# An early context chunk, tail products side by side, fewer rank products and banks turned by token tile in a perceiver layer

## The chip, the cores and the metric

The kernel runs on one core of one Trainium2 chip. The metric is the time of one execution on the device in microseconds (us); a time before or after is the median over several runs. Beside those runs one execution was profiled. Its instructions carry times counted from the start of its span.

## What the kernel computes

The reference is one perceiver layer in float32, on 512 tokens of width 512, with 8192 context rows of width 512:

```python
x = x + cross_attention(layernorm(x), ctx, ctx)       # 16 heads of 32, the context taken twice as keys and values
x = x + self_attention(layernorm(x))                  # attends over an axis of length 1: out(v(x))
x = x + mixture_of_experts(layernorm(x))
# experts: gate logits x @ W_gate, the best 2 of 8 experts for each token, softmax over the two
for e in range(8):
    h = gelu(x @ W_in[e] + b_in[e], approximate=False)    # 512 -> 2048
    out = out + combine[..., e, None] * (h @ W_out[e] + b_out[e])   # 2048 -> 512
```

In the self attention the sequence axis has length 1, so its softmax is 1 and only the values and the output projection are left.

## The kernel before

Large products are made in three parts: each operand is split into a high part (ScalarE casts it to fp32r) and a low part (VectorE or GpSimd subtracts the high part), and hi x hi, hi x lo and lo x hi are added in PSUM. Small or narrow products stay plain float32. P is 128, ET = QT = 4 (blocks of 128 features, tiles of 128 tokens), D is 32, CAP = 160 (slots of an expert: 128 main ones and a tail of 32), NMC = 4 layers ("mc") of 512 hidden features of an expert, MT = 4 blocks of 128 in each, NX = 8 experts.

The stages run one behind the other, each with its own program for each engine; within a stage the engines meet only through semaphores, and each engine takes its instructions in the order of its program.

1. `project_queries` (L153): layer norm of x, queries, split of the key and value weights, split of context chunk 0. `norm_transpose` (L124) turns the normed tokens with 16 transposes: bank `d` of PSUM collects feature block `d` of all four token tiles, and one increment of `turned` follows the last. ScalarE then copies bank by bank (`xt_hi`), VectorE makes `xt_lo`.
2. `attend_stream` (L256): loops over 16 chunks of 512 context rows. SP loads a chunk (1 MB) when the low part of the one before is made. In its program the 21 zero fills of two scratch tensors (`slots_dram`, `acc_dram`, used only by the experts) stand ahead of this loop. ScalarE splits the chunk (`split`) between the exponentials of the scores, the first two blocks of chunk 1 right behind the first pair of them. TensorE does scores, projections for the next chunk and outputs in turn.
3. `cross_output` (L529), `self_attention` (L622): the latter with `norm_transpose` again.
4. `route` (L711): norm, transposes, gate products, the best two, the mask of chosen experts, then the ranks: how many tokens ahead chose the same expert. The ranks of token tile t are the sum over tiles u up to t of a product with `before` (u = t) or `every` (u < t), and the totals are a fifth such sum. VectorE makes `r.x_lo` ahead of its copy of the ranks.
5. `send_to_experts` (L898): expert 0's tokens are gathered by products, the others by way of scratch in DRAM. Then for each expert e and layer mc (n = 4e + mc):

TensorE's order in a layer is `hidden(e, mc)` (12 main products into `hp[:, 0]`, L1054, then the tail's 32 narrow ones into `hp[:, 1]`, L1059), `output` of the layer before (12 main products into `yp`, L1092, then the tail's into `tp`, L1102), `turn_hidden(e, mc)` (four transposes L1068, then a fifth for the tail, L1071). ScalarE's: high part of the next layer's `wi` (L1143), high part of `wo` (L1147), GELUs of the main part (L1165) and of the tail (L1169). VectorE's: low part of the next `wi` (L1181), copy of `hp[:, 0]` (L1225), copy of `hp[:, 1]` (L1227), then in layer 0 `keep_rows` of the expert before (L1210, L1213), in layer 1 `keep_tail` (L1220), in layer 3 the low part of the next tokens (L1249); then the low part of `wo` (L1204), then high and low parts of the hidden values (L1256, L1258). Both transposing steps wait for their own copy:

```python
pe.wait_ge(pre_ready, 2 * n + 1)
for t in range(MT):
    last = nc.tensor.transpose(ht[:, 0, t * P:(t + 1) * P], pre[:, t * P:(t + 1) * P], ident[:, :])
last.then_inc(h_turned, 1)
pe.wait_ge(pre_ready, 2 * n + 2)
nc.tensor.transpose(ht[:, 1, 0:P], tail_pre[:, :], ident[:, :]).then_inc(h_turned, 1)
```

`keep_rows` waits for the last output tail of the expert before (`y_done`); `join_parts` (L1109) adds up four partial tails by one narrow product, behind the hidden products of layer 1.

Of the kernel before, what the change touches and what calls it, by code (L numbers as in the profile page):

```python
# [26 lines left out]
F32 = mybir.dt.float32  # L27
# [4 lines left out]
ALU = mybir.AluOpType  # L32
# [120 lines left out]
def project_queries(nc, ctx, opened, u, parts, x_dram, c_dram, w_in, b_in, b_cols, x_sb, ident, a):  # L153
# [27 lines left out]
    with opened() as block:  # L181
# [19 lines left out]
        def _(dve):  # L201
# [4 lines left out]
            for d in range(ET):  # L206
                dve.wait_ge(xt_ready, d + 1)
                nc.vector.tensor_tensor(xt_lo[:, d, :], turn[d][:, :], xt_hi[:, d, :].bitcast(F32),
                                        ALU.subtract).then_inc(xt_lo_ready, 1)
# [12 lines left out]
        def _(pe):  # L222
            pe.wait_ge(ident_made, 1)
            norm_transpose(nc, pe, xn, ident, turn, normed, turned)
            pe.wait_ge(xt_ready, ET)
            for g in range(NG):
                for a, (lhs, rhs) in enumerate(((wq_hi, xt_hi), (wq_lo, xt_hi), (wq_hi, xt_lo))):
                    if g == 0 and a == 1:
                        pe.wait_ge(wq_lo_ready, 1)
                    if g == 0 and a == 2:  # L230
                        pe.wait_ge(xt_lo_ready, ET)
# [6 lines left out]
        def _(act):  # L238
# [3 lines left out]
            act.wait_ge(turned, 1)  # L242
            for d in range(ET):
                nc.scalar.activation(xt_hi[:, d, :], turn[d][:, :], ACT.Copy).then_inc(xt_ready, 1)
# [11 lines left out]
def attend_stream(nc, ctx, c_dram, o_acc, p_sum, a, late, late_dram, slots_dram, acc_dram, blanked):  # L256
# [60 lines left out]
    with nc.Block() as block:  # L317
        @block.sync
        def _(sp):
            sp.wait_ge(blank_set, 2)  # L320
# [301 lines left out]
def self_attention(nc, ctx, opened, u, wv, bv, wo, bo, ident, x_sb, prefetch):  # L622
# [20 lines left out]
    with opened() as block:  # L643
# [6 lines left out]
        def _(pe):  # L650
            norm_transpose(nc, pe, xn, ident, turn, normed, turned)
            pe.wait_ge(xt_ready, ET)
            for f in range(ET):
                for a, (lhs, rhs) in enumerate(((wv_hi, xt_hi), (wv_lo, xt_hi), (wv_hi, xt_lo))):
                    if f == 0 and a == 1:
                        pe.wait_ge(wv_lo_ready, 1)
                    if f == 0 and a == 2:
                        pe.wait_ge(xt_lo_ready, ET)
# [15 lines left out]
        def _(act):  # L674
# [3 lines left out]
            act.wait_ge(turned, 1)  # L678
            for d in range(ET):
                nc.scalar.activation(xt_hi[:, d, :], turn[d][:, :], ACT.Copy).then_inc(xt_ready, 1)  # L680
# [5 lines left out]
        def _(dve):  # L686
# [4 lines left out]
            for d in range(ET):  # L691
                dve.wait_ge(xt_ready, d + 1)
                nc.vector.tensor_tensor(xt_lo[:, d, :], turn[d][:, :], xt_hi[:, d, :].bitcast(F32),
                                        ALU.subtract).then_inc(xt_lo_ready, 1)
# [16 lines left out]
def route(nc, ctx, opened, u, w_gate, b_out, ident, x_sb, r, good):  # L711
# [32 lines left out]
    made, gated, link, gap_ready, ratio_ready, masked = map(sem, (  # L744
        "ro_made", "ro_gated", "ro_link", "ro_gap_ready", "ro_ratio_ready", "ro_masked"))
    weights_turned, combine_t_ready, ranked, hi_ready, done = map(sem, (
        "ro_weights_turned", "ro_combine_t_ready", "ro_ranked", "ro_hi_ready", "ro_done"))

    with opened() as block:  # L749
# [6 lines left out]
        def _(pool):  # L756
            for first in (n for n in retired if n - 1 not in retired):
# [3 lines left out]
                           allow_small_or_imprecise_dtypes=True).then_inc(made, 1)  # L761
            pool.wait_ge(made, 1)
# [12 lines left out]
                           channel_multiplier=1).then_inc(r.numbered, 1)  # L775

        @block.tensor
        def _(pe):
            norm_transpose(nc, pe, xn, ident, turn, normed, turned)
            pe.wait_ge(small, 32)  # L780
            pe.wait_ge(xt_ready, ET)
            for t in range(QT):
                for d in range(ET):
# [3 lines left out]
            pe.wait_ge(made, 3)  # L787
            pe.wait_ge(masked, 1)
# [14 lines left out]
        def _(act):  # L803
            norm_scalar(nc, act, var, root, var_ready, root_ready)
            act.wait_ge(turned, 1)
            for d in range(ET):
                nc.scalar.activation(xt[:, d, :], turn[d][:, :], ACT.Copy).then_inc(xt_ready, 1)
# [7 lines left out]
        def _(dve):  # L815
# [20 lines left out]
            nc.vector.tensor_tensor(r.mask[:, :, :], first[:, :, :], second[:, :, :], ALU.add).then_inc(masked, 1)  # L836
# [15 lines left out]
            dve.wait_ge(hi_ready, 1)  # L852
            nc.vector.tensor_tensor(r.x_lo[:, :, :], xn[:, :, :], r.x_hi[:, :, :].bitcast(F32), ALU.subtract).then_inc(done, 1)
# [44 lines left out]
def send_to_experts(nc, ctx, opened, w_in, b_in, w_out, ident, x_sb, out_dram, r, inputs, slots_dram, acc_dram, sent, meta_loaded, landed,  # L898
# [51 lines left out]
    with opened() as block:  # L950
# [67 lines left out]
        def _(pe):  # L1018
# [26 lines left out]
            def hidden(e, mc):  # L1045
                n, b = NMC * e + mc, mc % 2
                pe.wait_ge(wi_lo_ready, n + 1)
                if mc == 0:
                    pe.wait_ge(xg_hi_ready, e + 1)
                    pe.wait_ge(xg_lo_ready, e + 1)  # L1050
                    pe.wait_ge(xt_ready, e + 1)
# [4 lines left out]
                last.then_inc(h_done, 1)  # L1056
                for d in range(ET):
# [15 lines left out]
            def output(e, mc, ends=False):  # L1073
# [7 lines left out]
                if mc == NMC - 1 and ends:  # L1081
                    tail_output(e, mc, b).then_inc(tail_done, 1)
                    main_output(mc, b).then_inc(y_done, 1)
                    join_parts(e)
                else:
                    main_output(mc, b)
                    tail_output(e, mc, b).then_inc(y_done, 1)

            def main_output(mc, b):
# [7 lines left out]
            def tail_output(e, mc, b):  # L1097
# [13 lines left out]
            def expert(e, last):  # L1111
                first = isinstance(e, int) and e == 0
                hidden(e, 0)
                if first:
                    output_biases()
                    pe.wait_ge(joins_made, 1)
                else:
                    output(e - 1, NMC - 1)
# [4 lines left out]
                output(e, 0)  # L1123
                turn_hidden(e, 1)
                hidden(e, 2)
                output(e, 1)
# [4 lines left out]
                output(e, 2)  # L1131
# [4 lines left out]
            output(NX - 1, NMC - 1, True)  # L1136
# [1050 lines left out]
```

## Time and profile before

| | |
|---|---|
| median of 3 runs | 1315.26 us (1313.79 to 1315.26) |
| the profiled execution | 1308.91 us, span 1307.2 us |
| TensorE busy | 1238.4 us, 95% of the span |
| VectorE busy | 971.2 us, 74% |
| ScalarE busy | 825.1 us, 63% |
| GpSimd busy | 147.1 us, 11% |
| mean granted TensorE clock | 0.971 of full |

The span begins at the first instruction and ends with the last; the execution's own time is 1.7 us longer. PE is TensorE's matmuls, PEld its weight loads, DVE VectorE, ACT ScalarE, POOL GpSimd, SPq the issuing queue of SyncE. A busy share is an average over all stages. The first query stage ends at about 30 us, the stream at about 899, routing at 988, and the experts fill the rest.

### The profile page before, as it was taken

How to read it: one execution, taken by the hardware profiler on the slowest of the kernel's cores; microseconds unless marked ns; L12 is line 12 of the kernel's file. 1: busy time of each engine (PE TensorE's matmuls, PEld its weight loads, DVE VectorE, ACT ScalarE, POOL GpSimd, SP SyncE). 2: the span in 40 equal slices, each digit the busy share in tenths (PEclk: the TensorE clock that was granted, in tenths of full speed). 3: DMA queues.
4: the chain of work that ended last, by engine and by line, in shares of the span. 5: the costliest groups of instructions: out<-in, count | busy, mean ns of one | idle time of the engine just before them, and what ended most of it. 6: DMA issues, size and time to landing. Idle time of an engine off the chain costs nothing. (4 is left out here: it accounts for less than half of the span.)

```text
span 1307.2 us, 22711 instructions
## 1 busy us (share of the span) xinstructions
PE 1238.4 (95%) x9306; PEld 727.0 (56%) x9306; DVE 971.2 (74%) x852; ACT 825.1 (63%) x1085; POOL 147.1 (11%) x118
## 2 busy tenths in 40 slices
PE   5799999999999999999999999997768999999997
PEld 4555555555555555555555555552557666666664
DVE  6277777777777777777777777787745788787885
ACT  4476767777677777676776767665212665666663
POOL 0110101001011010110100101000002022221212
PEclk9899999999999999999999999999875999999999
DMA  4611011010010110101101000012602777877761
GB/s 166 189 34 33 2 33 33 1 33 8 27 33 2 33 33 1 33 1 33 33 1 33 5 30 1 1 29 85 243 18 85 267 254 250 246 246 244 242 202 57
DMA packets 56380, 107.91 MB, mean 83 GB/s; under 512 B 5875, under 2 KB 6003, under 8 KB 56273
## 3 DMA queue, kind: packets, MB, share of 16 engines
q1 hardware_dynamic: 53568, 101.55, 23.7%
q0 software_dynamic: 2720, 5.09, 1.7%
q8 instruction: 65, 1.06, 0.3%
q14 instruction: 27, 0.21, 0.1%
HBM read 95.57 MB, written 12.14 MB: 82 GB/s over the span
## 5 line engine op out<-in xcount | busy, mean ns | idle before, releaser
L498 DVE TENSOR_TENSOR p_sum<-p_sum,as_p 128x2048 f32<-128x2048 f32 x252 | 577.2, 2291 | 190.3 <-ACT as_p L465 189.5
L465 ACT ACTIVATE as_p<-as_s 128x1024 f32<-128x1024 f32 x512 | 496.1, 1022 | 122.9 <-PE as_s L394 122.8
L409 PE MATMUL as_o<-as_p,as_v 128*32 128x512 f32 x2048 | 247.1, 599 | 1.6 <-DVE o_acc L506 1.4
L346 POOL TENSOR_TENSOR as_c_lo<-as_c,as_c_hi 128x512 fp32r<-128x512 f32 x60 | 78.6, 1311 | 693.1 <-ACT as_c_hi L457 693.1
L394 PEld LDWEIGHTS as_s<-as_q_hi,as_k_hi 32*128 32x128 f32 x1024 | 49.4, 182 | 164.6 <-issue 152.1
L394 PE MATMUL as_s<-as_q_hi,as_k_hi 32*128 32x512 f32 x1024 | 129.6, 495 | 9.6 <-ACT as_p L465 8.8
L409 PEld LDWEIGHTS as_o<-as_p,as_v 128*32 128x32 f32 x2048 | 53.0, 109 | 125.0 <-issue 121.0
L394 PE MATMUL as_s<-as_q_lo,as_k_hi 32*128 32x512 f32 x1024 | 104.2, 392 | 0.0
L394 PE MATMUL as_s<-as_q_hi,as_k_lo 32*128 32x512 f32 x1024 | 104.0, 391 | 0.0
L1165 ACT ACTIVATE se_h<-se_ht,se_b_cur 128x128 f32<-128x128 f32 x128 | 36.5, 369 | 99.1 <-PE se_ht L1068 99.1
L1181 DVE TENSOR_TENSOR se_wi_lo<-ei_wi,se_wi_hi 128x2048 fp32r<-128x2048 f32 x32 | 73.3, 2291 | 30.9 <-ACT se_wi_hi L1143 30.9
L449 ACT ACTIVATE as_k_hi<-as_proj,as_bk 128x512 fp32r<-128x512 f32 x63 | 43.3, 687 | 59.8 <-PE as_proj L375 59.8
L446 ACT ACTIVATE as_v<-as_proj 128x512 f32<-128x512 f32 x62 | 37.1, 599 | 67.6 <-PE as_proj L375 67.6
L375 PE MATMUL as_proj<-as_w_hi,as_c_hi 128*128 128x512 f32 x248 | 75.4, 426 | 1.8 <-PEq L181 1.8
L375 PE MATMUL as_proj<-as_c_hi,as_w_hi 128*128 128x512 f32 x252 | 74.9, 419 | 0.0
L1204 DVE TENSOR_TENSOR se_wo_lo<-ei_wo,se_wo_hi 128x2048 fp32r<-128x2048 f32 x32 | 73.0, 2282 | 0.9
L375 PE MATMUL as_proj<-as_w_hi,as_c_lo 128*128 128x512 f32 x248 | 69.6, 403 | 0.0
L375 PE MATMUL as_proj<-as_c_hi,as_w_lo 128*128 128x512 f32 x252 | 68.9, 395 | 0.0
L375 PE MATMUL as_proj<-as_w_lo,as_c_hi 128*128 128x512 f32 x248 | 68.7, 399 | 0.0
L375 PE MATMUL as_proj<-as_c_lo,as_w_hi 128*128 128x512 f32 x252 | 68.5, 393 | 0.0
L1143 ACT ACTIVATE se_wi_hi<-ei_wi 128x2048 fp32r<-128x2048 f32 x32 | 62.8, 1962 | 0.3 <-PEq L749 0.3
L1147 ACT ACTIVATE se_wo_hi<-ei_wo 128x2048 fp32r<-128x2048 f32 x32 | 62.4, 1950 | 0.0
(250 smaller groups left out, 1609.9 us busy)
## 6 DMA issues: line engine op xcount, KB each, us to landing
ei_wi<-w_in SPq DMA_DIRECT2D x32, 1024.0 KB, 6.7
ei_wo<-w_out SPq DMA_DIRECT2D x32, 1024.0 KB, 5.5
as_c<-ctx_t SPq DMA_DIRECT2D x16, 1024.0 KB, 5.3
slots_scratch<-as_zeros SPq DMA_DIRECT2D x10, 256.0 KB, 3.9
acc_scratch<-as_zeros SPq DMA_DIRECT2D x10, 256.0 KB, 3.9
pq_w<-xw_in SPq DMA_DIRECT2D x1, 2048.0 KB, 12.1
se_tokens<-slots_scratch SPq DMA_DIRECT2D x7, 256.0 KB, 5.4
x_sb<-x SPq DMA_DIRECT2D x4, 256.0 KB, 3.5
```

Source lines behind the costliest of these rows:

```text
L346: nc.gpsimd.tensor_tensor(c_lo[b][:, d, :], c[:, d, :], c_hi[b][:, d, :].bitcast(F32), ALU.subtract).then_inc(c_lo_ready, 1)
L375: last = nc.tensor.matmul(bank, left, right, start=(part == 0 and d == 0), stop=(part == 2 and d == ET - 1))
L394: last = nc.tensor.matmul(s[r][:, j % 2 * NQ:(j % 2 + 1) * NQ], keys[rows, g, t * P:(t + 1) * P], queries[rows, g, :], start=(part == 0), ...
L409: last = nc.tensor.matmul(o[j * D:(j + 1) * D, :], v[b][:, t, feats], p[step % PR][:, j * NQ:(j + 1) * NQ], start=(t == 0), stop=(t == KT ...
L446: nc.scalar.activation(v[b][:, i, :], bank, ACT.Copy).then_inc(v_ready, 1)
L449: nc.scalar.activation(k_hi[:, i, :], bank, ACT.Identity, bias=bk[:, i:i + 1]).then_inc(k_hi_ready, 1)
L465: nc.scalar.activation(p[step % PR][:, pair * 2 * NQ:(pair + 1) * 2 * NQ], s[r][:, :], ACT.Exp, scale=SCALE).then_inc(p_ready[step % PR], 1)
L498: nc.vector.tensor_tensor(sums, sums, p[step % PR][:, :], ALU.add).then_inc(p_summed[step % PR], 1)
L1143: nc.scalar.activation(wi_hi[mc % 2][:, :, :], wi[mc][:, :, :], ACT.Copy).then_inc(wi_hi_ready, 1)
L1147: nc.scalar.activation(wo_hi[mc % 2][:, :, :], wo[mc][:, :, :], ACT.Copy).then_inc(wo_hi_ready, 1)
L1181: nc.vector.tensor_tensor(wi_lo[mc % 2][:, :, :], wi[mc][:, :, :], wi_hi[mc % 2][:, :, :].bitcast(F32), ALU.subtract).then_inc(wi_lo_ready, 1)
L1204: nc.vector.tensor_tensor(wo_lo[b][:, :, :], wo[mc][:, :, :], wo_hi[b][:, :, :].bitcast(F32), ALU.subtract).then_inc(wo_lo_ready, 1)
```

## The change

- SP issues the load of chunk 1 ahead of the zero fills; the loop starts with chunk 2.
- `norm_transpose` gives each token tile a bank of its own and increments `turned` for each tile; the copies and subtractions behind it go by token tile, in all three stages that use it.
- The rank products: `r.mask` gets a fifth tile of zeros, and one product for each distance ("ahead") covers all tiles at once, with fewer columns each time.
- `r.x_lo` is made on GpSimd, in four instructions.
- In the experts the hidden products' tail is taken out of `hidden` and put between the main and tail output products of the layer before. VectorE's copy of it (`keep_hidden_tail`) comes behind the low part of `wo`. ScalarE copies the next expert's tail tokens (`xt`) later.

```diff
@@ norm_transpose
-            last = nc.tensor.transpose(banks[d][:, t * P:(t + 1) * P], xn[:, t, d * P:(d + 1) * P],
+            last = nc.tensor.transpose(banks[t][:, d * P:(d + 1) * P], xn[:, t, d * P:(d + 1) * P],
                                        ident[:, :])
-    last.then_inc(turned, 1)
+        last.then_inc(turned, 1)
+def of_tile(xt, t):
+    return xt[:, :, t * P:(t + 1) * P]
+def turned_tile(banks, t):
+    return banks[t][:, :].rearrange("p (d n) -> p d n", n=P)
@@ project_queries, self_attention; route without xt_lo
-            act.wait_ge(turned, 1)
-            for d in range(ET):
-                nc.scalar.activation(xt_hi[:, d, :], turn[d][:, :], ACT.Copy).then_inc(xt_ready, 1)
+            for t in range(QT):
+                act.wait_ge(turned, t + 1)
+                nc.scalar.activation(of_tile(xt_hi, t), turned_tile(turn, t), ACT.Copy).then_inc(xt_ready, 1)
@@ attend_stream, sync
+            load_chunk(1)
             sp.wait_ge(blank_set, 2)
...
-            with sp.Fori(1, NCH) as m:
-                sp.wait_ge(c_lo_ready, ET * m)
-                sp.dma_start(c[:, :, :], c_dram.rearrange("(t p) n -> p t n", p=P)[:, :, bass.ds(m * CH, CH)]).then_inc(c_loaded, 16)
+            with sp.Fori(2, NCH) as m:
+                load_chunk(m)
@@ route, gpsimd
+            nc.gpsimd.memset(r.mask[:, QT, :], 0.0).then_inc(unmasked, 1)
...
+            for t in range(QT):
+                pool.wait_ge(hi_ready, 1)
+                nc.gpsimd.tensor_tensor(r.x_lo[:, t, :], xn[:, t, :], r.x_hi[:, t, :].bitcast(F32), ALU.subtract).then_inc(lo_ready, 1)
@@ route, tensor
-            pe.wait_ge(xt_ready, ET)
             for t in range(QT):
+                pe.wait_ge(xt_ready, t + 1)
                 for d in range(ET):
...
-            for t in range(QT + 1):
-                for u in range(min(t + 1, QT)):
-                    last = nc.tensor.matmul(ranks[:, t * NX:(t + 1) * NX], (before if u == t else every)[:, :],
-                                            r.mask[:, u, :], start=(u == 0), stop=(u == min(t, QT - 1)))
+            for ahead in range(QT + 1):
+                last = nc.tensor.matmul(ranks[:, ahead * NX:(QT + 1) * NX], (every if ahead else before)[:, :],
+                                        r.mask[:, 0:QT + 1 - ahead, :].rearrange("p t e -> p (t e)"),
+                                        start=(ahead == 0), stop=(ahead == QT))
@@ route, vector
-            dve.wait_ge(hi_ready, 1)
-            nc.vector.tensor_tensor(r.x_lo[:, :, :], xn[:, :, :], r.x_hi[:, :, :].bitcast(F32), ALU.subtract).then_inc(done, 1)
@@ send_to_experts, tensor
                 last.then_inc(h_done, 1)
+            def hidden_tail(e, mc):
+                if mc == 0:
+                    pe.wait_ge(xt_ready, e + 1)
                 for d in range(ET):
                     for j in range(MT):
...
+            def outputs_of(e, mc, behind):
+                main_output(e, mc)
+                hidden_tail(*behind)
+                tail_output(e, mc).then_inc(y_done, 1)
...
-                output(e, 0)
+                outputs_of(e, 0, (e, 1))
                 turn_hidden(e, 1)
@@ send_to_experts, scalar, layer 3
-                        nc.scalar.activation(xt[:, :, :], turn[:, :, P:CAP], ACT.Copy).then_inc(xt_ready, 1)
                         nc.scalar.activation(xg_hi[:, :, :], turn[:, :, 0:CAP], ACT.Copy).then_inc(xg_hi_ready, 1)
                     wait_reuse(act, y_done, n - 1)
                     split_out(e, mc)
+                    if mc == NMC - 1 and not last:
+                        act.wait_ge(h_done, 2 * (n + 1))
+                        act.wait_ge(xg_lo_ready, e + 2)
+                        nc.scalar.activation(xt[:, :, :], turn[:, :, P:CAP], ACT.Copy).then_inc(xt_ready, 1)
@@ send_to_experts, vector
                 nc.vector.tensor_copy(pre[:, :], hp[:, 0, :]).then_inc(pre_ready, 1)
+
+            def keep_hidden_tail(n):
                 dve.wait_ge(h_done, 2 * n + 2)
                 nc.vector.tensor_copy(tail_pre[:, :], hp[:, 1, 0:P]).then_inc(pre_ready, 1)
...
                     wait_reuse(dve, y_done, n - 1)
                     split_out(n, mc)
+                    keep_hidden_tail(n)
                     for t in range(0, MT, 2):
```

For the last layer of all, TensorE makes the tail's output first and then the main one, before and after the change alike.

## Rows read from the trace of the kernel before

**Rows 1.** Timeline, start of the stream: start, duration, engine, line, operation, [idle before, releaser].

```profile
44.57 0.96 SPq L328 DMA_DIRECT2D as_c<-ctx_t  x1
53.95 1.15 ACT L457 ACTIVATE as_c_hi<-as_c 128x512 fp32r<-128x512 f32 x2 [5.08 <-DMA as_c<-ctx_t]
56.15 0.80 PE L394 MATMUL as_s<-as_q_hi,as_k_hi 32*128 32x512 f32 x4 [7.11 <-ACT as_p L465]
```

**Rows 2.** Windows: stretch, length, busy time (instructions) of each engine, PEclk, DMA.

```profile
17.40:20.60 3.20, 3.20 (x9) 2.52 (x8) 3.20 (x4) 2.94 (x4) 0.00 (x0) 0.50 0.01 6
907.00:924.00 17.00, 14.07 (x33) 6.00 (x32) 15.43 (x22) 0.80 (x2) 0.00 (x0) 1.00 0.00 0
56.00:61.00 5.00, 4.85 (x20) 3.49 (x21) 3.55 (x2) 2.86 (x4) 1.15 (x1) 0.50 0.00 0
968.00:1013.50 45.50, 36.63 (x169) 29.83 (x168) 20.70 (x65) 15.29 (x22) 9.39 (x8) 0.58 0.20 65
```

**Rows 3.** Timeline, first product behind the turned tokens in project_queries.

```profile
15.79 1.21 PE L233 MATMUL pq_proj<-pq_xt_hi,pq_wq_hi 128*128 128x512 f32 x4 [2.15 <-ACT pq_xt_hi L244]
```

**Rows 4.** Timeline of routing, and the page's group of GpSimd subtractions in the stream.

```profile
971.41 5.47 PE L784 MATMUL ro_gate<-ro_wg,ro_xt 128*128 128x8 f32 x32 [2.25 <-ACT ro_xt L807]
...
980.13 0.56 PE L792 MATMUL ro_ranks<-ff_mask,ro_before 128*128 128x8 f32 x2 [3.25 <-DVE ff_mask L836]
...
986.09 0.56 PE L795 MATMUL ro_ranks<-good,ro_every 128*128 128x1 f32 x2
...
L346 POOL TENSOR_TENSOR as_c_lo<-as_c,as_c_hi 128x512 fp32r<-128x512 f32 x60 | 78.6, 1311 | 693.1 <-ACT as_c_hi L457 693.1
```

**Rows 5.** Timeline of TensorE in layer 2 of expert 0, and two later starts.

```profile
1019.82 0.65 PE L1068 MATMUL se_ht<-ident,se_pre 128*128 128x128 f32 x4
...
1020.34 1.18 PE L1054 MATMUL se_hp<-se_wi_hi,se_xg_hi 128*128 128x512 f32 x4
...
1023.31 1.08 PE L1059 MATMUL se_hp<-ei_wi,se_xt 128*32 128x128 f32 x32
...
1024.32 0.50 PE L1092 MATMUL se_yp<-se_wo_hi,se_h_hi 128*128 128x512 f32 x1
...
1027.27 1.07 PE L1102 MATMUL se_tp<-ei_wo,se_h 128*32 128x512 f32 x8
...
1028.26 0.66 PE L1068 MATMUL se_ht<-ident,se_pre 128*128 128x128 f32 x4
...
1033.71 0.50 PE L1092 MATMUL se_yp<-se_wo_hi,se_h_hi 128*128 128x512 f32 x1
...
1064.76 0.66 PE L1068 MATMUL se_ht<-ident,se_pre 128*128 128x128 f32 x4
```

**Rows 6.** Timeline of VectorE in the same layer.

```profile
1024.20 2.29 DVE L1181 TENSOR_TENSOR se_wi_lo<-ei_wi,se_wi_hi 128x2048 fp32r<-128x2048 f32 x1 [1.47 <-ACT se_wi_hi L1143]
...
1026.40 0.69 DVE L1225 COPY se_pre<-se_hp 128x512 f32<-128x512 f32 x1
...
1027.01 0.28 DVE L1227 COPY se_tail_pre<-se_hp 128x128 f32<-128x128 f32 x1
```

**Rows 7.** Timeline, first layer of expert 1 and the start of its second.

```profile
1046.32 0.69 DVE L1210 COPY se_parts<-se_tp 128x512 f32<-128x512 f32 x1 [1.20 <-PE se_tp L1102]
...
1046.59 0.27 PE L1071 MATMUL se_ht<-ident,se_tail_pre 128*128 128x128 f32 x1
...
1049.59 1.08 PE L1059 MATMUL se_hp<-ei_wi,se_xt 128*32 128x128 f32 x32
1049.79 0.29 DVE L1256 CAST se_h_hi<-se_h 128x256 fp32r<-128x256 f32 x1
...
1050.48 1.02 PE L1109 MATMUL se_tp<-se_parts,se_joins 128*32 128x512 f32 x2
```

**Rows 8.** Timeline, first layer of expert 0.

```profile
1009.84 0.23 PEld L1071 LDWEIGHTS se_ht<-ident,se_tail_pre 128*128 128x128 f32 x1
...
1011.64 2.29 DVE L1204 TENSOR_TENSOR se_wo_lo<-ei_wo,se_wo_hi 128x2048 fp32r<-128x2048 f32 x1
```

More of the change, by code:

```diff
@@ L677, in _ @@
             nc.scalar.activation(wo_hi[:, :, :], wo[:, :, :], ACT.Copy).then_inc(w_hi_ready, 1)
-            act.wait_ge(turned, 1)
-            for d in range(ET):
-                nc.scalar.activation(xt_hi[:, d, :], turn[d][:, :], ACT.Copy).then_inc(xt_ready, 1)
+            for t in range(QT):
+                act.wait_ge(turned, t + 1)
+                nc.scalar.activation(of_tile(xt_hi, t), turned_tile(turn, t), ACT.Copy).then_inc(xt_ready, 1)
             for f in range(ET):
@@ L690, in _ @@
                                     ALU.subtract).then_inc(wv_lo_ready, 1)
-            for d in range(ET):
-                dve.wait_ge(xt_ready, d + 1)
-                nc.vector.tensor_tensor(xt_lo[:, d, :], turn[d][:, :], xt_hi[:, d, :].bitcast(F32),
+            for t in range(QT):
+                dve.wait_ge(xt_ready, t + 1)
+                nc.vector.tensor_tensor(of_tile(xt_lo, t), turned_tile(turn, t), of_tile(xt_hi, t).bitcast(F32),
                                         ALU.subtract).then_inc(xt_lo_ready, 1)
@@ L743, in route @@
         "ro_var_ready", "ro_root_ready", "ro_small", "ro_chain", "ro_normed", "ro_turned", "ro_xt_ready"))
[L744 to L747, printed above, removed]
+    made, gated, link, gap_ready, ratio_ready, masked, unmasked = map(sem, (
+        "ro_made", "ro_gated", "ro_link", "ro_gap_ready", "ro_ratio_ready", "ro_masked", "ro_unmasked"))
+    weights_turned, combine_t_ready, ranked, hi_ready, lo_ready, done = map(sem, (
+        "ro_weights_turned", "ro_combine_t_ready", "ro_ranked", "ro_hi_ready", "ro_lo_ready", "ro_done"))
     with opened() as block:
@@ L775, in _ @@
                            channel_multiplier=1).then_inc(r.numbered, 1)
+            for t in range(QT):
+                pool.wait_ge(hi_ready, 1)
+                nc.gpsimd.tensor_tensor(r.x_lo[:, t, :], xn[:, t, :], r.x_hi[:, t, :].bitcast(F32), ALU.subtract).then_inc(lo_ready, 1)
         @block.tensor
@@ L804, in _ @@
             norm_scalar(nc, act, var, root, var_ready, root_ready)
-            act.wait_ge(turned, 1)
-            for d in range(ET):
-                nc.scalar.activation(xt[:, d, :], turn[d][:, :], ACT.Copy).then_inc(xt_ready, 1)
+            for t in range(QT):
+                act.wait_ge(turned, t + 1)
+                nc.scalar.activation(of_tile(xt, t), turned_tile(turn, t), ACT.Copy).then_inc(xt_ready, 1)
             nc.scalar.activation(r.x_hi[:, :, :], xn[:, :, :], ACT.Copy).then_inc(hi_ready, 1)
@@ L835, in _ @@
             dve.wait_ge(link, 2 + 4 * QT)
-            nc.vector.tensor_tensor(r.mask[:, :, :], first[:, :, :], second[:, :, :], ALU.add).then_inc(masked, 1)
+            nc.vector.tensor_tensor(r.mask[:, 0:QT, :], first[:, :, :], second[:, :, :], ALU.add).then_inc(masked, 1)
             dve.wait_ge(ratio_ready, 1)
@@ L1050, in hidden @@
                     pe.wait_ge(xg_lo_ready, e + 1)
-                    pe.wait_ge(xt_ready, e + 1)
+                    if isinstance(e, int) and e == 0:
+                        pe.wait_ge(xt_ready, 1)
                 for a, (lhs, rhs) in enumerate(((xg_hi, wi_hi), (xg_hi, wi_lo), (xg_lo, wi_hi))):
@@ L1071, in turn_hidden, with last_outputs, main_output @@
                 nc.tensor.transpose(ht[:, 1, 0:P], tail_pre[:, :], ident[:, :]).then_inc(h_turned, 1)
-            def output(e, mc, ends=False):
+            def outputs_of(e, mc, behind):
+                main_output(e, mc)
+                hidden_tail(*behind)
+                tail_output(e, mc).then_inc(y_done, 1)
+            def last_outputs(e, mc):
+                tail_output(e, mc).then_inc(tail_done, 1)
+                main_output(e, mc).then_inc(y_done, 1)
+                join_parts(e)
+            def main_output(e, mc):
                 n, b = NMC * e + mc, mc % 2
@@ L1080, in output @@
                     wait_reuse(pe, y_ready, e)
[L1081 to L1089, printed above, removed]
                 for m in range(MT):
@@ L1116, in expert @@
                     pe.wait_ge(joins_made, 1)
+                    hidden_tail(e, 0)
                 else:
-                    output(e - 1, NMC - 1)
+                    outputs_of(e - 1, NMC - 1, (e, 0))
                 turn_hidden(e, 0)
@@ L1122, in expert @@
                     join_parts(e - 1)
-                output(e, 0)
+                outputs_of(e, 0, (e, 1))
                 turn_hidden(e, 1)
                 hidden(e, 2)
-                output(e, 1)
+                outputs_of(e, 1, (e, 2))
                 turn_hidden(e, 2)
@@ L1130, in expert @@
                     turn_tokens(e + 1)
-                output(e, 2)
+                outputs_of(e, 2, (e, 3))
                 turn_hidden(e, 3)
@@ L1135, in _ @@
             rolled(pe, NX, expert)
-            output(NX - 1, NMC - 1, True)
+            last_outputs(NX - 1, NMC - 1)
         @block.scalar
```

22 lines of the change are left out of this document (13 added, 9 removed).

## The prediction

> **What bounds the kernel now.** I first read the page's chain of waits: it runs nearly all on TensorE (PE), and through the attention stream and the experts PE is busy in every slice. So a step is worth time only where PE waits, or where PE's own work shrinks. Then I went through the timeline at each place that the diff touches. The reader should see four things. In the stream PE waits once, for context chunk 1 [rows 1]. In the two norm-and-transpose stages before a projection, and in routing, PE waits for ScalarE (ACT) copies [rows 3, 4]. In the experts PE goes without a break from layer to layer [rows 5]. And VectorE (DVE) there has little room: at an expert's first layer it is behind PE [rows 7]. Times are sums against the profiled execution (1308.91 us, span 1307.2, so 1.7 lies outside); the median of the three runs is 1315.26, and I add the same difference to it. Changes under 0.2% (2.6 us) can't be told from none here.
>
> **Chunk 1 ahead of the zero fills.** The load is issued at 44.57, behind 21 fills that SP issues; ACT then waits 5.08 us for it and PE 7.11 [rows 1]. Its semaphore has long been reached when the stage opens, so in front of the fills it goes out at about 30.4 and would have landed some 10 us before ACT wants it. What is queued behind it are the fills, a few us later, which nothing reads before the experts. Gain: 5.08 directly. After the wait PE runs at 1.2 GHz, 4.85 us busy from 56 to 61 [rows 2]; at 2.4 GHz that is 2.4 less. But PE still idles 7.11 - 5.08 = 2.0 us, and an idle of 2.15 us before the first projection was followed by half clock from 17.4 to 20.6 us [rows 2, 3]. So between 5.1 and 7.5; I take **-6.3**.
>
> **Turned banks by token tile.** Before, ACT starts its four copies when all 16 transposes are done, and PE waits 2.15 us; self-attention shows the same 2.15, routing 2.25 [rows 3, 4]. With a bank per token tile three copies run beside the transposes and only the last (about 0.5) stays: up to 1.6 each. In the first stage ACT still makes the high part of the weights when the first tiles are turned, and DVE's low parts gate the third product; bounds 0 and 1.6, I take **-0.8**. In self-attention nothing else gates: **-1.6** (up to 3.2 if a stretch of half clock goes with it). In routing the gate products of tile 0 need only tile 0's copy: **-2.1** of 2.25.
>
> **Rank products.** 28 issues of TensorE stand between 980.13 and 986.09 [rows 4]: 0.213 us each. The change needs 5 products, 10 issues: 2.1 instead of 6.0, **-3.8**, taking 8 to 40 columns as equally dear; PE is the path here, since DVE waits for the ranks. The low part of x leaves DVE, where after this it would have ended later than the ranks, for GpSimd: 4 x 1.311 = 5.2 us by the nearest row [rows 4], begun when ACT has split x (about 2 us after the last copy) and so done about 5 us before the stage ends. Nothing is queued behind it; with that cover gone it would cost what exceeds it. At worst it delays the stage by 1.
>
> The Trainium skill ("SBUF — State Buffer", "SBUF: two separate sides") speaks against this move: a VectorE instruction with two SBUF inputs and a GpSimd one that reads SBUF lock each other out for a whole instruction. By that rule one of routing's small DVE steps waits for at most one such subtraction, and the sum would be 1.3 higher.
>
> These parts give -6.3 - 0.8 - 1.6 - 2.1 - 3.8 = **-14.6**, with bounds -11 and -18.4.
>
> **Tails side by side: what PE gains.** A layer of an expert before [rows 5]: turn the hidden layer 0.52 (1019.82 to 1020.34), main hidden products 2.97, hidden tail 1.01, main output 2.95, output tail 0.99; together 8.44. Tails use a quarter of the array's columns, and each change of shape costs. Four products take 1.18 and the first of them 0.50, so the spacing is 0.227 and twelve take 2.73: changing to the tail's shape costs about 0.23. Followed by another tail-shaped product the hidden tail takes 0.89 (1049.59 to 1050.48 [rows 7]) instead of 1.01. New layer: 0.52 + 2.74 + 2.95 + 0.89 + 1.00 = 8.10, a gain of 0.35, or 11 us over 32 layers if PE stayed the bound.
>
> **What it costs.** keep_hidden_tail now stands behind split_out on DVE, and turn_hidden still waits for both copies: PE's fifth transpose waits for the tail's copy, and behind it on PE stand the next layer's products. That copy now waits for the 2.20 us low part of wo, and at an expert's first layer for keep_rows too.
>
> First layer [rows 7]: keep_rows starts at 1046.32, 1.2 behind the previous output tail, and the instruction behind the low part of wo starts at 1049.79. There the tail's copy would now stand: 0.28 and 0.07 to PE give 1050.14, while the fifth transpose ran at 1046.59. **A hold of 3.6 us.**
>
> Other layers [rows 5, 6]: from the first transpose (1019.82) over ACT's GELUs and its high part of wi to DVE's low part of wi (1024.20) 4.38, that subtraction 2.20, the main copy 0.61, low part of wo 2.20, tail's copy 0.35: 9.74. PE comes back to its fifth transpose after 8.10 + 0.4 = 8.5, so it is held 1.2. After a hold the next layer is spared: the main GELUs are done already, and the loop from one fifth transpose to the next is 8.46. So in a round: 3.6 in layer 0, none in 1, 1.2 in 2, 0.2 in 3 (where DVE also makes the low part of the tokens).
>
> A round (R to R) before: 1064.76 - 1028.26 = 36.5. After: 4 x 8.10 = 32.4, the holds 5.0, turning the next tokens 0.95 (1028.26 to 1033.71, against 4.50 in a layer without) and join_parts 0.9, which now changes shape by itself (1.02 is its row [rows 7]): 39.3. The old waits for the tail's rows and low parts vanish in it. **+2.8 a round**, 7 rounds, and 0.5 for the layers left over: **+20.1**.
>
> First expert: the low part of wo starts at 1011.64 [rows 8], about 1.0 earlier with the tail behind the bias products; 2.20 and 0.35 later the fifth transpose can run, at 1013.2 instead of 1009.84. That is 3.4, less what the side-by-side tails return, more if the next products stay at half clock: between 1 and 4, I take **+2.5**. The last layers keep their order: 0.
>
> **The clock.** An idle of 2.15 us was followed by granted 0.50, one of 2.9 us (in 907 to 924, before plain f32 products) was not [rows 2]. A hold of 3.6 before fp32r products is nearest the first. A stretch as long as the one after the 2.15 (at least 3.2 us) loses 1.6 of PE's work, and PE has no slack in layer 1. Bounds 0 and two such stretches, 3.2, a round. I take 1.2, since part of a stretch may fall into the hold itself, seven times: **+8.4**.
>
> **Sum:** -14.6 + 20.1 + 2.5 + 8.4 = **+16.4**: 1325.3 for a profiled execution, **1331.7** as a median.
>
> **Rivals.**
> - *The holds come, the clock stays at 2.4 GHz.* For it: the idle of 2.9 us. Sum +8, less where the early gains reach their bounds: 1323. Chance 0.22.
> - *Each hold costs two stretches of half clock.* For it: after the wait for chunk 1 half clock held through 56 to 61 [rows 2]. 7 x 3.2 in place of 8.4: +30, 1346. Chance 0.08.
> - *The clock stays up all along (other side).* Routing to the second layer runs at a mean 0.58, with PE busy 36.6 us [rows 2]. If shorter idles let PE keep 2.4 GHz there, up to 14 us more go; with no clock loss at the holds that is -6: 1309. It decides faster once more than 10.6 of those 14 are won. Against it: PE was busy 80% of those 45.5 us and the clock stayed low. Chance 0.06.
> - *The holds are absorbed,* the change does what it says: -14.6 - 11 = -26, 1289. Only if DVE's split were far ahead of PE; at the first layer it is behind. Chance 0.05.
> - *The early load brings nothing,* chunk 1 still late because of the fills beside it: +23, 1338. One transfer of 1 MB has over 18 us. Chance 0.04.
>
> The forecast keeps 0.55. **Range** 1319 to 1342: below, the holds without clock loss and the best early gains (-18.4 + 20.1 + 1 = +3); above, a loss of 2.4 a round and the weak ends. **Chances:** faster 0.09, within 0.2% 0.05, slower 0.86.
>
> **What would show it.** PE's wait before the first scores with chunk 1 falls from 7.1 to about 2; products behind the copies start 1.5 to 2 us sooner; rank products in 2.1; routing's end 6 us nearer its start. In the experts: L1068 to the fifth transpose about 4 us apart at each first layer, waiting for the tail's copy; rounds of 39 to 41; GELUs of tails late. It is wrong if rounds are 36 or shorter, or if the granted clock there stays 1.00 throughout (then the size is).

## The result: 1.7% slower

The changed kernel takes 1335.39 us (median of four runs, 1334.57 to 1336.11) against 1314.53 for the kernel before on the same chip; the ratio is 1.017, 95% interval 1.0151 to 1.0189 (a ratio is the measured one with its interval and not exactly the quotient of the two medians, here 1.016). By the medians that is 20.9 us; 16.4 were forecast, and 1331.7 in all. The profiled execution of the changed kernel has a span of 1333.2 against 1307.2. Both move from one execution to the next, the kernel before by 8 us (1306.5 to 1314.9 in twenty runs), so what is read from one trace is taken from stretches and compared over several traces below. Among the executions of the experiments one of e7 took 2947.8 us; nothing here explains it, and e7's median is the same without it.

**The profile after, ahead of the experts.** Timeline, in the columns of the rows before; first the lines that answer to [rows 1, 3], then those that answer to [rows 4].

```profile
14.57 1.21 PE L243 MATMUL pq_proj<-pq_xt_hi,pq_wq_hi 128*128 128x512 f32 x4 [0.69 <-ACT pq_xt_hi L254]
27.91 0.38 SPq L332 DMA_DIRECT2D as_c<-ctx_t  x1
...
46.30 1.14 ACT L471 ACTIVATE as_c_hi<-as_c 128x512 fp32r<-128x512 f32 x2
48.50 0.63 PE L408 MATMUL as_s<-as_q_hi,as_k_hi 32*128 32x512 f32 x4 [1.92 <-ACT as_p L479]
...
961.61 6.83 PE L802 MATMUL ro_gate<-ro_wg,ro_xt 128*128 128x8 f32 x32
964.34 4.58 POOL L793 TENSOR_TENSOR ff_x_lo<-ff_row,ff_x_hi 128x512 fp32r<-128x512 f32 x4 [9.07 <-ACT ff_x_hi L826]
971.69 0.62 PE L809 MATMUL ro_ranks<-ff_mask,ro_before 128*128 128x40 f32 x2 [3.25 <-DVE ff_mask L854]
973.82 0.56 PE L813 MATMUL ro_ranks<-good,ro_every 128*128 128x1 f32 x2
985.74 2.04 PE L1071 MATMUL se_hp<-se_wi_hi,se_xg_hi 128*128 128x512 f32 x4 [1.20 <-DVE se_xt L1313]
```

ACT no longer waits for chunk 1, and PE's wait before its scores is 1.92 instead of 7.11. The copies of the turned tokens cost 0.69 instead of 2.15; in routing the gate products follow without a wait. The ranks begin at 971.69 and end 2.13 later, not 5.96. GpSimd is done with the low part of x at 968.9, ahead of them. The first hidden product of expert 0 starts at 985.74 instead of 998.02: 12.3 us are won up to here.

**In the experts.** PE around the first layer of expert 2, with VectorE's instructions that it waits for; these answer to [rows 5, 7]. A layer is counted from one fifth transpose to the next, and a hold is PE's idle time ahead of a fifth transpose.

```profile
1069.89 0.28 PE L1092 MATMUL se_ht<-ident,se_tail_pre 128*128 128x128 f32 x1
1070.53 0.70 PE L1071 MATMUL se_hp<-se_wi_hi,se_xg_hi 128*128 128x512 f32 x2 [0.37 <-issue]
...
1076.21 1.08 PE L1080 MATMUL se_hp<-ei_wi,se_xt 128*32 128x128 f32 x32
...
1078.08 0.65 PE L1089 MATMUL se_ht<-ident,se_pre 128*128 128x128 f32 x4
1078.30 0.69 DVE L1237 COPY se_parts<-se_tp 128x512 f32<-128x512 f32 x1 [1.62 <-PE se_tp L1125]
1078.91 0.74 DVE L1240 TENSOR_SCALAR se_y<-se_yp,se_meta 128x512 f32<-128x512 f32 x1
1079.57 2.28 DVE L1231 TENSOR_TENSOR se_wo_lo<-ei_wo,se_wo_hi 128x2048 fp32r<-128x2048 f32 x1
1081.77 0.28 DVE L1256 COPY se_tail_pre<-se_hp 128x128 f32<-128x128 f32 x1
1082.11 0.33 PE L1092 MATMUL se_ht<-ident,se_tail_pre 128*128 128x128 f32 x1 [3.38 <-DVE se_tail_pre L1256]
```

The hidden tail has its products at 1077.3, but VectorE copies them only at 1081.77: ahead of that copy stand the old expert's two rows (1.27, and those wait 1.62 for PE's own tail output) and the low part of wo (2.20). PE's fifth transpose, and all that is queued behind it, waits 3.38 us. The view of waits, PE in the experts (in total, times, longest), has little else:

```profile
PE se_ht L1092 <- DVE se_tail_pre L1256: 33.7, 16, 3.4
PE se_hp L1071 <- issue: 2.0, 5, 0.5
```

Windows behind this hold (columns as in [rows 2]):

```profile
1082.00:1083.00 1.00, 0.89 (x4) 0.75 (x5) 0.88 (x4) 0.53 (x4) 1.00 (x1) 0.98 1.04 387
1083.00:1086.00 3.00, 3.00 (x9) 2.31 (x8) 1.30 (x2) 3.00 (x4) 0.38 (x1) 0.50 1.07 298
1086.00:1087.00 1.00, 1.00 (x4) 0.47 (x3) 1.00 (x1) 0.90 (x1) 0.00 (x0) 0.81 0.05 6
```

The granted clock is 0.50, so 1.2 GHz, for about 3.4 us, in which PE is never idle: 1.7 us of its work lost. Each of the seven holds has such a stretch; the one at 1206.77 has one of 6.8 us, and it and the one at 1165.40 lie in stretches that begin 0.9 and 0.5 us before the hold ends. A round, from the fifth transpose of one first layer to that of the next expert, is (1290.57 - 1040.58) / 6 = 41.7 us; before it was 36.5 [rows 5].

```profile
1040.58 0.33 PE L1092 MATMUL se_ht<-ident,se_tail_pre 128*128 128x128 f32 x1 [3.39 <-DVE se_tail_pre L1256]
...
1290.57 0.33 PE L1092 MATMUL se_ht<-ident,se_tail_pre 128*128 128x128 f32 x1 [3.29 <-DVE se_tail_pre L1256]
```

### The profile page after: what moved, and what is told of

It is laid out like the page before. It is cut to its first block and busy times, and to the rows that moved or that the text cites. A ratio compares the mean times of both kernels' runs of the same rounds, so it can differ in the third digit from the quotient of the medians.

```text
span 1333.2 us, 22686 instructions
## 1 busy us (share of the span) xinstructions
PE 1244.4 (93%) x9288; PEld 735.9 (55%) x9288; DVE 967.8 (73%) x851; ACT 829.2 (62%) x1085; POOL 153.6 (12%) x123
```

## The experiments

Ratios are to the kernel before, run beside each on the same chip (1311.0 us; 1309.2 for e8, 1310.9 for e10). Beside the changed kernel it took 1314.5, so a difference in us between the first row and another carries up to some 5 us of that; the rounds are free of it. "Round" is read as above, over six rounds. Line numbers are each kernel's own.

| kernel | us | ratio, 95% | round |
|---|---|---|---|
| changed kernel | 1335.4 | 1.017, 1.0151 to 1.0189 | 41.7 |
| e1 copy first | 1305.0 | 0.9946, 0.9925 to 0.9967 | 37.7 |
| e2 late copy alone | 1368.6 | 1.0437, 1.0411 to 1.0464 | 44.2 |
| e3 experts as before | 1297.5 | 0.9883, 0.9851 to 0.9915 | 36.5 |
| e4 rows behind, copy ahead | 1284.1 | 0.9792, 0.9767 to 0.9816 | 34.7 |
| e5 chunk alone | 1304.1 | 0.9950, 0.9931 to 0.9969 | |
| e6 banks alone | 1304.8 | 0.9954, 0.9938 to 0.9971 | |
| e7 ranks alone | 1307.1 | 0.9970, 0.9954 to 0.9987 | |
| e8 filled hold | 1321.7 | 1.0093, 1.0073 to 1.0112 | 40.0 |
| e9 as e3, rows behind | 1290.4 | 0.9839, 0.9819 to 0.9859 | 35.6 |
| e10 rows behind, copy late | 1300.0 | 0.9916, 0.9894 to 0.9938 | 37.0 |

**e1: the tail's copy directly behind the main copy.**

```diff
                     keep_hidden(n)
+                    keep_hidden_tail(n)
...
                     split_out(n, mc)
-                    keep_hidden_tail(n)
```

> The changed kernel with the tail's copy put back directly behind the main copy on DVE, in front of keep_rows and of the low part of wo; TensorE's new order stays. If the copy's place makes the holds (my theory), the waits of L1092 for the tail's copy, 33.7 us in all, are gone, with them the half clock after each, and a round falls from 41.6 us to about 37.4: the low part of wo now waits for a tail that TensorE makes later, so it isn't back at 36.5. The time falls by 7 x 4.2 = 29 us, to about 1305. If TensorE's new order itself costs the time (rival), the rounds stay above 40 and the time above 1325.

30 us faster than the changed kernel (28 of them by the rounds, 7 x 4.0), and no hold: PE never waits for this copy after the first expert. The place of one copy of 0.28 us, in this order of VectorE's other work, decides the sign. But the round is 37.7, longer than before, since other waits took its place. The view of waits in e1:

```profile
PE se_yp L1114 <- DVE se_h_lo L1288: 8.9, 13, 0.9
PE se_tp L1125 <- DVE se_tail_y L1247: 8.1, 7, 1.2
```

VectorE itself now stands at the tail's copy until PE has made the tail, and the old expert's rows are late behind it.

**e2: the kernel before with the copy late, nothing else.**

```diff
+            def keep_hidden_tail(n):
                 dve.wait_ge(h_done, 2 * n + 2)
...
                     split_out(n, mc)
+                    keep_hidden_tail(n)
```

> The kernel before with one edit: the tail's copy stands behind the low part of wo on DVE. If the copy's place makes the holds, the fifth transpose is held 3.4 to 3.6 us at each expert's first layer also in TensorE's old order, a round is 40.9 us at full clock and about 42.5 with one stretch of half clock, and the time rises by 7 x 6 = 42 us, to about 1355. If TensorE's order is the cause, the copy has over 1 us of slack and the time stays within 5 us of the kernel before.

The direction holds, the size doesn't: 57.5 us slower where 42 were expected. Holds of 0.6, 0.8 and 3.4 come in three of four layers. Much of the rest is clock; windows behind one of its holds of 3.4:

```profile
1144.00:1145.00 1.00, 0.00 (x0) 0.00 (x0) 1.00 (x1) 0.00 (x0) 0.81 (x1) 0.96 0.96 340
1145.00:1151.00 6.00, 5.13 (x13) 3.92 (x13) 4.04 (x7) 4.42 (x6) 2.15 (x1) 0.50 0.63 152
1151.00:1152.00 1.00, 1.00 (x18) 0.59 (x20) 0.82 (x2) 0.00 (x0) 0.00 (x0) 0.63 0.00 0
```

Half clock for 6.8 us instead of 3.4, at a hold of the same length; so at six of e2's seven. This is what my rival "two stretches of half clock" priced at 3.2 a round (5.9 us of PE's time at half clock lose 2.9); it came true, in another kernel than the one it was made for.

**e3: the changed kernel with the experts of before.**

```diff
-                outputs_of(e, 0, (e, 1))
+                output(e, 0)
```

(and so on: the whole of `send_to_experts` as before)

> The changed kernel with the experts' stage of the kernel before: what the early chunk, the turned banks and the rank products bring. The changed kernel's first hidden product of expert 0 starts 12.3 us earlier than before (985.74 against 998.02), so by either theory of the experts this one is 12 to 15 us faster than the kernel before, about 1302; if the early stages' gain is given back by the clock or a later wait, it is less than 8.

13.5 us faster than the kernel before (15.3 by the ratio): the three early parts are worth what they were priced at, and all of the loss is in the experts. The rounds are 36.5 again.

**e4: the tail's copy ahead of the low part of wo, the old expert's rows last.**

```diff
-                    elif mc == 0:
-                        keep_rows(e - 1, e)
...
+                    keep_hidden_tail(n)
                     wait_reuse(dve, y_done, n - 1)
                     split_out(n, mc)
-                    keep_hidden_tail(n)
+                    if mc == 0 and not first:
+                        keep_rows(e - 1, e)
```

> The changed kernel with another order on DVE alone: tail's copy, low part of wo, and in layer 0 keep_rows last of the three; TensorE's order stays side by side. By my theory, worked out from the rows of the kernel before, no fifth transpose is held more than 1 us, PE is the bound in most layers, and a round is 34.6 to 35.5 us: 7 us less than in the changed kernel and 1 to 1.9 less than before, so the time is 1285 to 1294. If the side-by-side order gains nothing by itself, the round is 36.5 or more and the time 1302 or more.

The fastest of all, 27 us below the kernel before and 51 below the changed one. PE's view of waits has two left: one ahead of expert 0's first hidden product (the second line), and one behind the last fifth transpose of all (the first line, at 1268.58), where the order is that of before. In the rounds between it waits for nothing. A round is 1.8 us shorter than before.

```profile
PE se_tp L1125 <- ACT se_h L1196: 1.8, 1, 1.8
PE se_hp L1071 <- DVE se_xt L1313: 1.2, 1, 1.2
```

**e9: how much of that is the tails side by side?** e3 with the rows behind `split_out`.

```diff
-                    elif mc == 0:
-                        keep_rows(e - 1, e)
...
                     split_out(n, mc)
+                    if mc == 0 and not first:
+                        keep_rows(e - 1, e)
```

> The changed kernel with the experts' products in the order of the kernel before (tails not side by side, tail copy behind the main copy) and one edit on VectorE: keep_rows behind split_out at an expert's first layer. With keep_rows ahead of it this order took 1297.5 (rounds of 36.5 us, 0.7 of them PE's wait for the old tail's rows in layer 1); with side by side tails and keep_rows behind it took 1284.1 (rounds of 34.7, no wait). If the gain is that of the tails standing side by side: 1290 to 1293, since only the wait of 0.7 a round goes (rounds of 35.5 to 35.8), and about 7 us remain for the side by side order. If all of it is VectorE's order: 1284 and rounds of 34.7 here too.

1290.4: placing the rows gives 7.1 us in the old order of products, and the side-by-side order 6.3 more (e4 against e9). A layer without other work in it is 8.11 instead of 8.45. The two runs were made on different chips; the rounds, 34.7 against 35.6, say the same.

**e10: the rows behind, the copy still late.**

```diff
-                    elif mc == 0:
-                        keep_rows(e - 1, e)
...
                     keep_hidden_tail(n)
+                    if mc == 0 and not first:
+                        keep_rows(e - 1, e)
```

> The changed kernel with one edit on VectorE: at an expert's first layer keep_rows goes behind keep_hidden_tail; the tail's copy stays behind split_out. By my step the hold of 3.4 in layer 0 is keep_rows (1.35) and the low part of wo (2.2) together, so here about 1.0 is left of it, no longer than the holds of layers 2 and 3, and no half clock follows: rounds of about 37 instead of 41.6, and 1335.4 less 7 x 4.6 gives 1303. Rival (the low part of wo alone makes the hold, or the clock falls behind a hold of 2 us too): a hold over 2 stays in layer 0 with half clock behind it, rounds of 39 to 40, 1317 to 1324.

1300.0 where 1303 was expected, 35 us faster than the changed kernel. Behind the first expert's first hold of 2.1 these are left, in layers 2 and 0:

```profile
PE se_ht L1092 <- DVE se_tail_pre L1256: 10.5, 15, 1.0
```

None of them is followed by half clock: layer 1 takes 9.36 instead of 10.9. So the hold of 3.4 needed keep_rows and the low part of wo together. In layer 0 it is 0.2 to 0.75 here, some 2.9 shorter: the 1.27 of the rows and the 1.62 that VectorE waits ahead of them. Alone, the late copy costs 37.0 - 34.7 = 2.3 a round.

**e8: the hold filled with work.** Added products that nothing reads, at the first layer of experts 1 to 7.

```diff
                 last.then_inc(h_turned, 1)
+                if mc == 0 and not (isinstance(e, int) and e == 0):
+                    for t in range(12):
+                        nc.tensor.matmul(ht[:, 1, P:MC], xg_hi[:, t % ET, 0:P], wi_hi[0][:, t % ET, P:MC], start=True, stop=True)
                 pe.wait_ge(pre_ready, 2 * n + 2)
```

> The changed kernel with work added: at the first layer of experts 1 to 7, between the fourth and the fifth transpose, TensorE makes twelve products of 384 columns (about 2 us) into a part of the bank that nothing reads. They fill the hold and move nothing else, so the fifth transpose still waits for the tail's copy and starts at the same time after it. If the idle before the next products is what takes the clock down (my step), the stretch of half clock behind each hold goes: layer 1 takes about 9.1 instead of 10.9 us, rounds fall from 41.6 to about 39.8, and the kernel gets 12 to 13 us faster than the changed kernel, 1322 to 1323, though it does more. Rival (the clock falls for another reason, the plain f32 products of the tails side by side, or the transfers beside it): half clock stays, and the time is that of the changed kernel, 1335, or a little more.

1321.7, as the step said: 13.7 us faster than the changed kernel (7 x 1.7 = 12 by the rounds) with 84 products more. Timeline, then the window behind it, where the clock is now full:

```profile
1074.10 2.36 PE L1093 MATMUL se_ht<-se_wi_hi,se_xg_hi 128*128 128x384 f32 x12
1077.72 0.33 PE L1095 MATMUL se_ht<-ident,se_tail_pre 128*128 128x128 f32 x1 [1.26 <-DVE se_tail_pre L1259]
```

```profile
1078.00:1082.00 4.00, 4.00 (x16) 2.35 (x15) 2.28 (x4) 3.92 (x6) 0.99 (x1) 1.00 0.97 288
```

The layer with the hold is as long as in the changed kernel (12.2), the one behind it 9.4 instead of 10.9. So the half clock comes from PE's idle time, not from the kind of products or the transfers beside it.

**e5, e6, e7: the early parts, each alone in the kernel before.**

```diff
+            load_chunk(1)
             sp.wait_ge(blank_set, 2)
```

> The kernel before with one edit, the load of context chunk 1 issued ahead of the zero fills. My step: 6.3 us faster, and with the half clock that the trace of the changed kernel still shows behind the shorter idle, 5 to 7.5 us faster (ratio 0.994 to 0.996); PE's wait before the first scores of chunk 1 falls from 7.1 to about 2. Rival (the early load brings nothing, chunk 1 is late because of the fills beside it, and the 8.6 us that the stream ended earlier came from the banks): within 1 us of the kernel before.

```diff
-            last = nc.tensor.transpose(banks[d][:, t * P:(t + 1) * P], xn[:, t, d * P:(d + 1) * P],
+            last = nc.tensor.transpose(banks[t][:, d * P:(d + 1) * P], xn[:, t, d * P:(d + 1) * P],
```

> The kernel before with one edit, the turned banks by token tile in all three stages. My step: 0.8 + 1.6 + 2.1 = 4.5 us faster; by the trace of the changed kernel up to 2 in the first stage, 1.6 in self-attention and only about 0.8 in routing, where the gate products then ran at a lower clock: 3.5 to 5 faster (ratio 0.996 to 0.9975). Rival (the waits move: what PE gains at the copies it loses again to the clock): under 2.6 us, not told from the kernel before. In the trace: PE's wait for the copies 0.69 instead of 2.15, and the gate products of routing either 5.5 us long (clock kept) or 6.8.

```diff
+            for ahead in range(QT + 1):
+                last = nc.tensor.matmul(ranks[:, ahead * NX:(QT + 1) * NX], (every if ahead else before)[:, :],
```

> The kernel before with one edit, the ranks by 5 products instead of 14, with the low part of x on GpSimd. My step: 3.8 us faster (ratio 0.997), the rank products in 2.1 us instead of 6.0. Rival (DVE or GpSimd become the path: the mask's sums or the low part of x end later than the old products would): 0 to 2 us faster, and a new wait of PE or DVE behind line 809's products.

By their ratios 6.6, 6.0 and 3.9 us faster, each to within 2 to 2.5. The sum, 16.5, and e3's 15.3 stand beside my 14.6. In e6 what is won in the first stage is for the most part lost again at once, since chunk 1 was not loaded earlier there:

```profile
53.36 1.15 ACT L467 ACTIVATE as_c_hi<-as_c 128x512 fp32r<-128x512 f32 x2 [7.07 <-DMA as_c<-ctx_t]
55.56 0.80 PE L404 MATMUL as_s<-as_q_hi,as_k_hi 32*128 32x512 f32 x4 [9.11 <-ACT as_p L475]
```

The first scores of the stream start 2.6 earlier than before (41.61 instead of 44.17) and PE's wait at chunk 1 grows by 2.0 [rows 1]. How much of the 2.6 is the banks' is open: in e5, with the old banks, they start at 40.74, since no stretch of half clock fell into its first 40 us. In e7 the ranks take 2.12 and the stretch from their start to expert 0 falls from 17.89 to 14.05, by 3.84. There GpSimd's subtractions ran beside the first of VectorE's small steps, and the wait ahead of the ranks was 3.49 instead of 3.25; in the changed kernel, where they were over by then, it was 3.25. The rows of e7, then the one of before:

```profile
973.97 4.58 POOL L779 TENSOR_TENSOR ff_x_lo<-ff_row,ff_x_hi 128x512 fp32r<-128x512 f32 x4 [10.53 <-ACT ff_x_hi L812]
978.16 0.40 DVE L828 TENSOR_TENSOR ro_gap<-ro_sorted 128x4 f32<-128x4 f32 x1
980.99 0.62 PE L795 MATMUL ro_ranks<-ff_mask,ro_before 128*128 128x40 f32 x2 [3.49 <-DVE ff_mask L840]
...
977.55 0.17 DVE L824 TENSOR_TENSOR ro_gap<-ro_sorted 128x4 f32<-128x4 f32 x1
```

One VectorE instruction, with two inputs from SBUF, took 0.40 instead of 0.17 and ended at 978.57, when GpSimd's last subtraction ended (978.55); that is the 0.24, seen once, in this one trace. The four steps with one input just ahead of it, beside the same subtractions, were as long as before (0.37 together). The Trainium skill ("SBUF — State Buffer", "SBUF: two separate sides") says that a VectorE instruction with two SBUF inputs and a GpSimd one that reads SBUF lock each other out of a shared port for a whole instruction; this trace agrees. The 1.3 that the prediction gave as the most that such a lock could cost became 0.24 in e7 and nothing in the change as made.

## Why the prediction was right, and where it was off

In the profiled executions:

| step | forecast | trace |
|---|---|---|
| up to expert 0's first hidden product | -14.6 | -12.3 |
| first expert | +2.5 | +2.1 |
| from its second layer's fifth transpose, 30 layers | +28.5 | +36.5 |
| end | 0 | -0.3 |
| sum | +16.4 | +26.0 |

**Chunk 1** was right in mechanism and size: issued at 27.91 and landed long before it was wanted, PE's wait 1.92 (2.0 forecast), 5.2 gained at the wait, 6.6 in e5. The transfer had 5.9 us to landing, and ACT took it up 18 us behind its issue. My rival that the load brings nothing is out.

**Banks:** the copies behave as told in all three stages (0.69, 0.69 and no wait). In the first stage the wait is 1.5 shorter (0.8 forecast), but how much stays can't be read: from the first transpose of the tokens to the first scores took 29.6 to 31.5 us in the eight traces with the new banks, and 34.2, 34.2, 35.4 and 31.0 in those with the old. In routing the wait of 2.25 went, but the gate products took 6.83 instead of 5.47 at a lower clock, so 0.9 stayed of 2.1 in this trace; the lower clock is not the banks' doing, for e5, with the old banks, has the wait of 2.25 and products of 6.97 behind it. In self-attention 0.4 of 1.6 stayed in the changed kernel's trace (from its transposes to those of routing 34.8 instead of 35.2), and about 3 in those of e1, e8, e9 and e10 (32.2 to 32.4); in e1 and e8 the clock from 925 to 945 was 1.00 and 0.97, in the changed kernel 0.81. e6 gives 6.0 for all three, within its uncertainty of my 4.5.

**Ranks and the low part of x** were right: 2.13 for the products, 3.84 in the stretch, no delay by GpSimd.

**-12.3 instead of -14.6.** The missing 2.3 is mostly one row: `co_total`, which no edit touches, took 5.34 instead of 3.64 behind the same idle of 2.87. It took 5.34 in eight of the nine traces with the early chunk or the new banks, and 3.64 in the ninth (e1) and in the three without either; whether the change makes the longer one likelier, twelve traces can't tell. Expert 0's first hidden product starts between 981.5 and 986.1 in the seven traces of kernels with all three early parts (mean 984.4), and at 998.0 and 999.2 in the two with the code of before up to there (mean 998.6): -14.2, near the forecast.

**Holds.** The step that decided the sign was right: the tail's copy at the end of VectorE's two large steps, 3.38 at the first layer (3.6 forecast), 1.0 in layer 2 (1.2), 2.06 in the first expert, and PE's layer of 8.10, for which e4 shows 8.11. But layer 0 took 12.2 where 11.7 was forecast, although its hold was shorter. The excess stands ahead of the hold: the next hidden product started 0.64 behind the fifth transpose, with 0.37 of "issue", where it had been 0.03. It shows in the layer where the loop jumps back, only in kernels with the late copy (the changed one, e2, e8, e10; in before, e1, e3, e4 and e9 the product starts 0.03 behind the transpose), and not in every round (0.28 in the sixth). I take it that the jump is normally hidden in the queue ahead of a product and lies open when the instruction before it has just waited. That was not tried by itself and is not shown: in the changed kernel's layer 3 the tail's copy ended 0.1 us ahead of the fifth transpose, and PE was not idle before it. The cause stays open. The size is 0.5 to 0.6 a round, which my sum lacked.

**Clock.** The step was right that a hold of 3.4 before fp32r products takes the clock down, and e8 shows that the idle does it. The term was too small: I took 1.2 of PE's work for each, on the ground that part of the stretch would fall into the hold. In five of the seven none did (in expert 2 it ran from 1083.0 on and lost 1.7), and layer 1 took 10.6 to 10.9, once 12.0 (mean 11.0), where it takes 9.37 at full clock (e4, e10). That is 1.6. The row that the step rested on was itself one of two outcomes: the idle of 2.15 ahead of the first projection, followed by 0.50 from 17.4 to 20.6 in the kernel before [rows 2, 3] and likewise in e7, was followed by 1.00 over the same stretch in e2 and e5. The idles of 3.3 to 3.4 had half clock in 14 of 14 (seven in the changed kernel, seven in e2).

**A small term too small:** layer 1 with `join_parts` takes 9.37 in e4, not 8.10 + 0.9. So a round had 0.5 more in layer 0, 0.4 more clock and 0.4 more for the join, and 0.1 less elsewhere: 1.2, seven times some 8.

So the mechanism was right and the experts' sum 8 us too small, while 1331.7 came near 1335.4 partly by luck: I carried the 6.35 us between the profiled execution of before and its median over to the kernel after, and the two profiled executions did not stand the same way to their medians (before's was a quick one, after's is 0.5 under its median). Of the rivals, "the holds come, the clock stays" is out by the windows and "absorbed" by the rounds. "The clock stays up all along" is out by the stretch from routing to the second layer, whose mean clock is 0.54 where it was 0.58 [rows 2]:

```profile
956.00:1001.50 45.50, 34.68 (x156) 28.60 (x157) 23.07 (x79) 16.07 (x23) 15.12 (x12) 0.54 0.16 51
```

## What to carry over

Where two engines hand a small piece back and forth in a tight loop, price its place in the queue, not its length: a copy of 0.28 us behind 3.5 us of other work cost 30 us, and moved ahead, with the old expert's rows behind, the same change gains 27. Look at each instruction ahead of it for a wait on the engine that will wait for it; here VectorE first waited 1.62 for PE's tail output, and all of that went into the hold. An idle of 3.4 us on PE cost its own length and then 1.6 to 2.9 us of work at half clock, 5 us or more; e10, with shorter holds in two layers and full clock, lost 2.3 a round in all. A gain ahead of a late transfer only lengthens the wait for it, so such edits are measured together too.

## What the runs showed of the hardware

- The same hold can cost twice: 3.38 us idle went with 3.4 us at 1.2 GHz in the changed kernel, 3.37 with 6.8 us in e2, and in one round of the changed kernel with the longer stretch too (layer 1 took 12.0, like those of e2).
- The same idle can cost or not: 2.87 us ahead of `co_total` was followed by products of 3.64 us in all in four traces (before, e1, e2, e7) and 5.34 in eight. In e1, with the same code up to there as the changed kernel, it was 3.64. The Trainium skill ("TensorE: Matmul & The Clock Gate", "Part 1: The HAM clock gate") says that the chip's window of activity runs free and that the number of slow products so changes from run to run; these traces agree. The time goes with the clock: of twenty executions of the kernel before, those of 1306.5 to 1308.5 us had a mean granted clock of 0.972 to 0.974, those of 1314.6 and 1314.9 one of 0.968 or 0.969. A difference of 0.006 is 15.7 us more at 1.2 GHz, by my estimate up to 7.8 us of PE's work, which is about what the time varies by.
- Twelve products of 384 columns that nothing needs, in a wait that is there anyway, saved 1.5 us of work behind it (layer 1 took 9.4 instead of 10.9).
- Beside GpSimd's subtractions one VectorE instruction with two SBUF inputs took 0.40 us instead of 0.17, until the subtraction ended (e7).
